# A graph attention layer: the low halves of h computed by VectorE instead of GpSimd

**Trace summary.** One profiled execution on the slowest core, in us unless ns is written; L12 is line 12 of the kernel. 1 busy time (PEld: TensorE's weight loads), 2 busy tenths in 40 slices (PEclk: granted clock), 3 DMA queues, 4 the chain that ended last, 5 costly groups with the idle time before them and its releaser, 6 DMA issues. The chain is left out here.

```text
span 255.2 us, 4875 instructions; the slowest of 8 cores (253.9 to 255.2 us)
## 1 busy us (share of the span) xinstructions
PE 207.3 (81%) x1743; PEld 123.0 (48%) x1743; DVE 216.0 (85%) x489; ACT 167.2 (66%) x314; POOL 85.2 (33%) x115
## 2 busy tenths in 40 slices
PE   0389343234799999896989999898999999999874
PEld 0289333234355555453445555444655555555331
DVE  2442699999999799999999999999976999781994
ACT  2396368000999864996877489698674778571682
POOL 2574360999000365129006608510001320000420
PEclk9999999999599999999999999999999999999999
DMA  6999539806800050004992002740000220000221
GB/s 139 303 218 205 111 55 143 146 1 113 135 3 0 3 82 3 0 4 134 118 155 49 3 0 76 124 52 3 0 3 0 82 85 0 4 1 3 76 89 44
DMA packets 7960, 17.62 MB, mean 69 GB/s; under 512 B 1024, under 2 KB 1536, under 8 KB 7936
## 3 DMA queue, kind: packets, MB, share of 16 engines
q0 software_dynamic: 2880, 8.39, 22.3%
q1 hardware_dynamic: 5056, 8.92, 11.3%
HBM read 21.50 MB, written 4.19 MB: 101 GB/s over the span
## 5 line engine op out<-in xcount | busy, mean ns | idle before, releaser
L806 PE MATMUL acc<-h_hi,prob_hi 128*128 128x460 f16 x256 | 92.3, 360 | 5.6 <-DVE prob_lo L656 4.9
L808 PE MATMUL acc<-h_hi,prob_lo 128*128 128x460 f16 x256 | 92.3, 361 | 0.0
L807 PE MATMUL acc<-h_lo,prob_hi 128*128 128x460 f16 x256 | 92.3, 361 | 0.0
L474 ACT ACTIVATE prob<-score,dots 128x512 f32<-128x512 f32 (+2 forms) x80 | 50.5, 631 | 45.1 <-DVE score L650 44.8
L650 DVE SCALAR_TENSOR_TENSOR score<-s_row,d_steep,gated 128x512 f32<-128x512 f32 (+2 forms) x80 | 57.6, 720 | 0.4 <-ACT s_row L459 0.3
L656 DVE SCALAR_TENSOR_TENSOR prob_lo<-prob,prob_hi 128x512 f16<-128x512 f32 (+2 forms) x80 | 50.2, 628 | 2.5 <-ACT prob_hi L479 2.1
L479 ACT ACTIVATE prob_hi<-prob 128x512 f16<-128x512 f32 (+2 forms) x80 | 43.6, 545 | 6.5 <-PE acc L808 4.0
L374 POOL TENSOR_TENSOR x_sb<-x_sb,scaled 128x460 f32<-128x460 f32 x15 | 19.9, 1344 | 63.7 <-ACT scaled L487 63.7
L808 PEld LDWEIGHTS acc<-h_hi,prob_lo 128*128 128x128 f16 x256 | 25.0, 98 | 25.6 <-issue 1.2
L806 PEld LDWEIGHTS acc<-h_hi,prob_hi 128*128 128x128 f16 x256 | 24.9, 97 | 24.0 <-DVE prob_lo L656 5.7
L432 ACT ACTIVATE open_d<-mask,dots 128x512 f16<-128x512 f16 (+1 forms) x62 | 36.0, 624 | 0.0
(11 more groups left out here) (60 smaller groups left out, 242.3 us busy)
## 6 DMA issues: line engine op xcount, KB each, us to landing
mask<-in_adj POOLq DMA_DIRECT2D x12, 512.0 KB, 9.5
x_sb<-in_x SPq DMA_DIRECT2D x8, 512.0 KB, 11.7
out<-x_sb SPq DMA_DIRECT2D x16, 256.0 KB, 2.0
mask<-in_adj POOLq DMA_DIRECT2D x4, 384.0 KB, 9.8
mask<-in_adj POOLq DMA_DIRECT2D x4, 128.0 KB, 6.7
w_dst_b<-in_w_dst SPq DMA_DIRECT2D x1, 256.0 KB, 22.9
w_src_b<-in_w_src SPq DMA_DIRECT2D x1, 256.0 KB, 4.3
w_sb<-in_w SPq DMA_DIRECT2D x1, 4.0 KB, 3.1
```

Source lines behind the costliest of these rows:

```text
L474: nc.scalar.activation(prob[:, n % 2, cols], score[:, n % 2, cols], ACT.Exp, bias=dots[:, j, 0:1]).then_inc(prob_ready, 1)
L806: nc.tensor.matmul(out_main, p_hi, hi[:, 0:MAIN], start=start, stop=False)
L807: nc.tensor.matmul(out_main, p_hi, lo[:, 0:MAIN], start=False, stop=False)
L808: last = nc.tensor.matmul(out_main, p_lo, hi[:, 0:MAIN], start=False, stop=stop)
```

**Old kernel.**

| what | value |
|---|---|
| time, median of 3 runs | 256.04 us (256.01 to 256.83) |
| span of the profiled execution, slowest core | 255.2 us (the eight cores: 253.9 to 255.2) |
| TensorE busy | 207.3 us, 81% |
| VectorE busy | 216.0 us, 85% |
| ScalarE busy | 167.2 us, 66% |
| GpSimd busy | 85.2 us, 33% |
| `h_lo` on GpSimd | 16 operations, 19.0 us |
| granted clock of TensorE, 65 to 73 us | 0.62 of full speed |
| granted clock of TensorE, 73 to 81 us | 1.00 of full speed |

**Reference program.**

```python
# x [8, 2048, 512] f32, adj [8, 2048, 2048] i32, w_src and w_dst [512], b [1]
h = maximum(layernorm(x), 0)
scores = (h @ w_src)[:, :, None] + (h @ w_dst)[:, None, :] + b
scores = leaky_relu(scores, 0.2)
scores = where(adj + eye == 0, -inf, scores)
out = x + softmax(scores, -1) @ h
```

**Patch.**

`h_lo` moves to VectorE's queue.

The subtraction that makes `h_lo` of a tile is the same. It is taken out of GpSimd's queue and put into VectorE's: tiles 0 and 1 behind the gate of block 0, tiles 2 and 3 behind the low half of unit 0's probability, tile u + 4 in unit u. GpSimd keeps the four loads of the adjacency of block 2 with their waits for `h_hi`.

```diff
             for g in range(G):
                 load_adj(1, g)
             fix_diagonal(1)
             pool.wait_ge(w_src_loaded, 16)
-            for t in range(T):
-                low_part_of_h(t)
-                if t in (8, 10, 12, 14):
-                    load_adj(2, (t - 8) // 2)
+            for g in range(G):
+                pool.wait_ge(h_hi_ready, 9 + 2 * g)
+                load_adj(2, g)
...
+            def low_part_of_h(t):
+                dve.wait_ge(h_hi_ready, t + 1)
+                nc.vector.tensor_tensor(h_lo[:, t, 0:H], h_full[:, t, :], h_hi[:, t, 0:H],
+                                        ALU.subtract).then_inc(h_lo_ready, 1)
...
             gates(0)
+            low_part_of_h(0)
+            low_part_of_h(1)
             open_tile(1, 0)
             open_tile(1, 1)
             search(1, 0)
...
             search(1, 1)
             low_halves(0)
+            low_part_of_h(2)
+            low_part_of_h(3)
             for bt in early_masks[1:]:
                 make_masks(*bt)
...
                 if j == 1 and b > 0:
                     finish_rest(b - 1)
+                if u + 4 < T:
+                    low_part_of_h(u + 4)
                 for bt in MASK.get(u, []):
                     make_masks(*bt)
```

More of the change, by code:

```diff
@@ L356, in norm_scalars @@
                                         ALU.mult).then_inc(shift_ready, 1)
[L358 to L361, removed]
             def product(k):
```

**After the run.** The edit hardly moved the run time (+0.39%).

The kernel became slightly slower: 257.43 us (median of 15 runs, 256.35 to 258.10) against 256.04 us, a ratio of 1.0039 with a 95% interval of 1.0022 to 1.0057. The forecast was 252.2 us.

The account below looks back on a forecast made before the run. It took VectorE as the chain before the first product and as the bound in block 0's units. A gain of 9.4 us less 5.0 and 0.6 gave 3.8 us faster, 252.2 us, within 249.3 to 255.3 in 8 of 10 cases.

Parts of the forecast that it names:

- the head: Stretch from the end of the search at 47.0 us to the first product, 18.4 us before the change, with VectorE as chain.
- the first product comes 9.4 us earlier: In the stretch before block 0's first product, VectorE is slow while GpSimd computes h_lo; without that, about 9.4 us are gained.
- the stretch put at 9 us: From the search's end to the first product: VectorE's operations, two added ones and trips through TensorE and ScalarE, estimated at 9 us.
- TensorE's clock need not start at half: At the first product of block 0, TensorE's clock need not start at half; no separate size given.
- VectorE becomes the bound at 2.6 us a unit: Units of block 0: one more h_lo makes VectorE's unit 2.6 us, against TensorE's 1.95 us at full clock.
- TensorE's lag of about 3 us: Units of block 0: TensorE runs about 3 us behind VectorE, absorbing part of the 8.5 us that fourteen h_lo add.
- 5 us are lost by unit 12: Block 0, units 0 to 11: of 8.5 us added by fourteen h_lo at 0.61 us, 5 us remain as loss.
- the sum: Whole kernel: 9.4 - 5.0 - 0.6 = 3.8 us faster, 252.2 us.
- GpSimd's diagonal and products cost 0.6 us near the end of block 0: Near the end of block 0: GpSimd's diagonal and products still slow VectorE, now without slack, costing 0.6 us more.

**Why the prediction was wrong.**

The main cause of the measured outcome: moving h_lo emptied GpSimd in the head, so that the first product came 12.5 us earlier, and filled VectorE in block 0, where VectorE has no gap, so that block 0 took 12.2 us longer (medians of the cores). By runs that took the parts out one by one, the subtractions on neither engine gave 12.6 us, and with them on VectorE 13.6 us were lost again. The measured parts, each as a difference of ratios to the kernel before and in us of 256:

| part | ratio | us |
|---|---|---|
| no subtractions at all, and GpSimd's other work moved behind the gate of block 1 (first product 11.7 us earlier, block 0 3.4 shorter, block 1 2.0 longer) | 0.9506 | -12.6 |
| the 16 subtractions, on VectorE | +0.0328 | +8.4 |
| three waits of VectorE for h_hi | +0.0101 | +2.6 |
| GpSimd's diagonal and products on the gate of block 1, and the clock behind them | +0.0104 | +2.7 |
| sum: the changed kernel | 1.0039 | +1.0 |

- *GpSimd's h_lo stretches VectorE in the head, and without it the first product comes 9.4 us earlier.* Right in kind, too small in size. With GpSimd silent a copy fell from 3.47 to 0.29 us, and the first product came 12.5 us earlier (65.1 to 52.6, medians of the cores). On the core that was read (core 1) two things were left out of the 9.4: the stretch put at 9 us took 7.7, and the search before it ended 2.0 us earlier (its last operation began at 47.03 us before, at 45.07 after). On other cores GpSimd had stretched the search still more (on core 0 53.9 us before, 43.8 after).
- *TensorE's clock need not start at half.* Right: 1.00 from 52 to 88 us on the slowest core. It bought nothing by itself, since VectorE bounded those units, as it nearly did before: in the kernel before, four of the eight cores had started the units at full clock, and their spans were those of the others (both medians about 254.5 us).
- *VectorE becomes the bound at 2.6 us a unit.* Right: ten units took 27.2 us (55.23 to 82.45, from score to score), of which 1.0 is a wait.
- *TensorE's lag of about 3 us absorbs a part, so 5 us are lost by unit 12.* This is the first step that failed. The lag belonged to the late start at half clock of the core that was read. In the kernel before, the first product of a unit began 1.7 to 3.2 us after the unit's low half was ready on the four cores that started at half clock (units 1 to 8), and 0.1 to 1.3 us after it on the four that started at full clock. With the early start at full clock it is at most 0.1 us on all eight, up to the waits for h_hi: TensorE stood right behind VectorE from the first unit (7 waits for prob_lo of 0.4 to 1.0 us in units 1 to 8 on the slowest core). So 8.4 us of the 9.6 were paid, as leaving the subtractions out showed.
- *No price was given to the wait for h_hi.* The second step, left out of the sum: in units 9 to 11 ScalarE makes h_hi only behind the exponential that this unit's own score feeds, and VectorE asked for it 1.02 us too early, three times. GpSimd had waited there for free. With these three subtractions put one unit later the waits are gone, and 2.6 us with them.
- *GpSimd's diagonal and products cost 0.6 us near the end of block 0.* The third step, undersized. They start when ScalarE has made h_hi of tile 14, and GpSimd no longer had its own subtractions before them. Before the change they began 3.6 us behind the gate of block 1; now they met it: an operation on 4 elements took 3.5 us instead of 0.16, TensorE stood for 3.2 to 4.8 us, and on the slowest core its clock then was half until 95 us. With that work made to wait until unit 15, block 0 was 5.0 us shorter, but the kernel only 2.7 us faster, since the work then stretched a mask and a score of block 1, which took 2.6 us longer.

By the Trainium skill ("SBUF — State Buffer", section "Who interferes with whom") a VectorE operation with two inputs in SBUF contends with a GpSimd operation that reads SBUF, while a reduction on VectorE never contends. The trace agrees in both: d_max, a reduction, took 0.68 us beside GpSimd's diagonal, as it does elsewhere, and high_part, with two inputs in SBUF, took 3.50 us. The section calls the shared pair an exclusive lock, and has it held, in VectorE's two-port modes, for the whole instruction of whoever issues first; here one VectorE operation stood for longer than one instruction of GpSimd, until at least two operations of the diagonal and both products of 1.25 us, all started after it, were over.

What stays open: what the collision would cost if it were taken away altogether, as no run did that without moving it into block 1. Of the 5.0 us that block 0 lost by it, about 1.6 are the clock, an estimate: with 90 matmuls that nobody reads put into TensorE's wait, four of the eight cores kept the full clock and took 8.9 us instead of 10.5 from the gate to the sums of block 0. The time of that run, a ratio of 1.0025 (1.0007 to 1.0043), shows no gain: on the other four cores the clock had fallen before, and the added matmuls ended 1.7 to 1.8 us behind the gate. Why the clock fell on these four and not on the others is not shown.

**What to carry to other kernels.**

An operation moved off a slow engine has two prices: its own time on the queue that receives it, paid nearly in full (8.4 of 9.6 us here) when that queue has no gap, and the waits that the old engine bore for free. Credit for slack must be read in the state after the change: slack that comes from a late start goes away with the late start. And when an engine is emptied, ask what it will start earlier, and beside which short operation of its neighbour that will then fall.

**What the runs showed of the hardware.**

- One VectorE operation of 128x4 elements stood for 3.50 to 3.52 us on all eight cores while GpSimd ran one f16 and f32 tensor operation behind the other, and ended 0.02 us after the last of them. The same operation without GpSimd took 0.16 us.
- GpSimd's issues of loads did not do this on the slowest core: three of them took 1.90 us from 45.28 us on, and VectorE's operations of that time took 0.16 to 0.56 us.
- GpSimd's own work is quicker where VectorE stands: its products took 1.25 us each then, and 1.56 us each where both engines went on by turns (3.12 us for two, beside a VectorE mask of 1.49 and a score of 1.75 us).
